# Cross-attention and mixture of experts: values and scores of later batches in the slots of the idle matmuls, one bias product, statistics shared by two engines

### What does this kernel compute?

```python
x = x + (softmax(layernorm(x) @ ctx.T / sqrt(128)) @ ctx) @ W_out.T + b_out
n = layernorm(x)
probs = softmax(n @ router_w.T)              # 16 experts, the best 4 kept
gate = zeros.at[top4].add(top4_probs)
shared = gelu(n @ shared_up) @ shared_down   # hidden 2 x 64
routed = (gelu(n @ routed_up) * gate) @ routed_down   # hidden 16 x 64
out = x + shared + routed
```

### What does the change do?

- `center_mat` is made on ScalarE instead of GpSimd. The centred keys of batches 1 to 3 (`center_other_keys`), one product for the bias of all three (`bias_of_values`, instead of one for each) and the values of batches 1 to 3 stand around the first transposes and `attend(0, 0)`, where `keep_warm(4)`, `(8)` and `(6)` stood. The bias is added on VectorE when the values are copied.
- `scores(1)` and `scores(2)` stand ahead of batch 0's token transposes (`scores(2)` was at g = 3). `up_half(1, 0)` stands ahead of `transpose_xn(0, 1)`.
- Half of batch 1's statistics is taken on VectorE, half on ScalarE. One power on GpSimd (`rstd_pair`) gives the second half of batch 0's scales after attention and all of batch 1's before it, 6 columns.
- `head_max(1)` and `head_bias(1)` stand ahead of `normalize(0, 1)`, and the copy of batch 0's second token half stands between batch 1's exponentials on ScalarE.
- `up_high` and `up_low`, two slices ahead of the loop and one at g = 2 and 3, are at g = 1, 2, 3 and at g = 1, 2, 4.

```diff
-UP_LAST = (2, 3)
-SCORES = (-1, 3, 12)
+UP_HIGH = (1, 2, 3)
+UP_LOW = (1, 2, 4)
+SCORES = (-1, -1, 12)
...
-        value_ps = [gb_ps[1], gb_ps[1]]
+        value_ps = [gb_ps[1], down_ps]
...
+            def rstd_pair():
+                half = J // 2
+                pool.wait_ge(mv2_tiles, half)
+                nc.gpsimd.tensor_scalar(var_pair[:, 0:half], mv2[:, 0, 0:half, 1], EPS, 1.0, ...)
+                nc.gpsimd.tensor_tensor(rs_pair[:, 0:half], var_pair[:, 0:half], mhalf[:, 0:half], ALU.pow)
+                pool.wait_ge(mv1_tiles, tiles1(1) + half)
+                nc.gpsimd.tensor_scalar(var_pair[:, J:J + half], mv1[:, 1, 0:half, 1], EPS, float(D), ...)
+                pool.wait_ge(ssq_tiles, half)
+                nc.gpsimd.tensor_scalar(var_pair[:, J + half:], ssq[:, half:], D * EPS, 1.0, ...)
+                pool.wait_ge(mv2_tiles, J)
+                nc.gpsimd.tensor_scalar(var_pair[:, half:J], mv2[:, 0, half:, 1], EPS, 1.0, ...)
+                nc.gpsimd.tensor_tensor(rs_pair[:, half:], var_pair[:, half:], mhalf[:, half:], ALU.pow)
             rstd1(0)
-            nc.gpsimd.tensor_tensor(center_mat[:, :], ident, mean_mat[:, :], ALU.subtract)
-            rstd2(0)
-            rstd1_of_squares(1)
+            rstd_pair()
...
                     for j in share:                      # softmax_exp, ScalarE
+                        if b == 1 and j == J // 2:
+                            copy_xnT(0, 1)
...
+            center_matrix()
             softmax_exp(0)
             copy_logits(0)
+            copy_centered()
             copy_probT(0)
             means_of_tokens(1)                           # now of half the tokens
             squares_of_tokens(1)                         # now of half the tokens
-            nc.scalar.copy(kc_rest[:, :], rest_ps[:, 0:(B - 1) * W_KEYS])
-            copy_xnT(0)                                  # with up_high(0), up_high(1) inside
+            copy_xnT(0, 0)
             softmax_exp(1)
...
-                if g == UP_LAST[0]:
-                    up_high(2)
+                if g in UP_HIGH:
+                    up_high(UP_HIGH.index(g))
...
+            values(slice(0, 1), 1)                       # VectorE
+            copy_first_probT()
             denominator(0, 0)
-            copy_first_probT()
-            values(slice(0, 1), 1)
             denominator(0, 1)
+            stats1_of_half()
             for i in range(2):
                 attention_out(0, i)
                 stats2(0, i)
             normalize(0, 0)
+            head_max(1)
+            head_bias(1)
             normalize(0, 1)
-            attention_head(1)
+            router_logits(0)
             values(slice(1, B), 2)
-            router_logits(0)
             router_top(0)
             router_gate(0)
             denominator(1)
-            up_low(0)
-            up_low(1)
...
-                if g == UP_LAST[1]:
-                    up_low(2)
+                if g in UP_LOW:
+                    up_low(UP_LOW.index(g))
...
             project_router()                             # TensorE
-            project_values(range(0, 1))
-            keep_warm(8)
+            project_first_values()
+            transpose_prob(0, 0)
+            bias_of_values()
+            project_values(1)
+            project_values(2)
             attend(0, 0)
             transpose_prob(0, 1)
-            keep_warm(6)
+            project_values(3)
             attend(0, 1)
-            center_other_keys()
-            project_values(range(1, B))
+            scores(1)
+            scores(2)
             transpose_xn(0, 0)
-            scores(1)
-            transpose_xn(0, 1)
             up_half(0, 0)
+            up_half(1, 0)
+            transpose_xn(0, 1)
             up(0)
```

More of the change, by code:

```diff
@@ L74, in upto, with tiles1 @@
     return b + 2
+def tiles1(b):
+    return (0, J, J + J // 2, 2 * J + J // 2)[b]
 def finished_batch(g):
@@ L136, in xattn_moe_kernel @@
         down_f = sb("down_f", [P, C, D])
-        kc_rest = sb("kc_rest", [P, (B - 1) * W_KEYS])
+        kc_rest = sb("kc_rest", [P, (B - 1) * W_KEYS + W_TOK])
+        value_bias = kc_rest[0:KEYS, (B - 1) * W_KEYS:]
         vproj = sb("vproj", [KEYS, B, W_TOK])
-        mhalf = sb("mhalf", [P, J])
+        mhalf = sb("mhalf", [P, 2 * J])
         bn1 = sb("bn1", [P, B, J, 6])
@@ L143, in xattn_moe_kernel @@
         rs1 = sb("rs1", [P, B, J])
+        var_pair = sb("var_pair", [P, 2 * J])
+        rs_pair = sb("rs_pair", [P, 2 * J])
         nmax = sb("nmax", [P, B, J])
@@ L152, in xattn_moe_kernel, with rs1_of, rs2_of @@
         result = sb("result", [P, B, J, D])
+        def rs1_of(b):
+            return rs_pair[:, J:] if b == 1 else rs1[:, b, :]
+        def rs2_of(b):
+            return rs2[:, b, :] if b else rs_pair[:, 0:J]
         bn2 = sb("bn2", [P, B, J, 6])
@@ L214, in xattn_moe_kernel @@
             "const_ready", "kbar_done", "kc_ready", "vproj_done", "vproj_ready"))
+        var_pair_ready, rs_pair_ready = sem("var_pair_ready"), sem("rs_pair_ready")
         center_ready, kcrest_done, kcrest_ready = map(sem, ("center_ready", "kcrest_done", "kcrest_ready"))
@@ L285, in _ @@
             pool.wait_ge(const_ready, 3)
[L287 to L294, removed]
@@ L296, in rstd1 @@
             def rstd1(b):
                 for i, share in enumerate(shares(b)):
[L298 to L307, removed]
@@ L309, in rstd2 @@
-            def rstd2(b):
-                for i, share in enumerate(shares(b)):
-                    rstd(b, share, mv2, var2, rs2, mv2_tiles, var2_ready, rs2_ready,
-                         upto(b) if b else i + 1, 1.0)
-            rstd1(0)
-            pool.wait_ge(ld_weights, 16)
-            pool.wait_ge(mean_ready, 1)
-            nc.gpsimd.tensor_tensor(center_mat[:, :], ident, mean_mat[:, :], ALU.subtract).then_inc(center_ready, 1)
-            rstd2(0)
-            rstd1_of_squares(1)
+                    t = slice(share.start, share.stop)
@@ new lines, in rstd1 @@
+                    n = i + 1 if b == 0 else b + 1
+                    pool.wait_ge(mv1_tiles, tiles1(b) + t.stop)
+                    nc.gpsimd.tensor_scalar(var1[:, b, t], mv1[:, b, t, 1], EPS, float(D),
+                                            ALU.add, ALU.mult).then_inc(var1_ready, 1)
+                    pool.wait_ge(var1_ready, n)
+                    nc.gpsimd.tensor_tensor(rs1[:, b, t], var1[:, b, t], mhalf[:, t], ALU.pow).then_inc(rs1_ready, 1)
+            def rstd2(b):
+                pool.wait_ge(mv2_tiles, J * (b + 1))
+                nc.gpsimd.tensor_scalar(var2[:, b, :], mv2[:, b, :, 1], EPS, 1.0,
+                                        ALU.add, ALU.mult).then_inc(var2_ready, 1)
+                pool.wait_ge(var2_ready, b)
+                nc.gpsimd.tensor_tensor(rs2[:, b, :], var2[:, b, :], mhalf[:, 0:J], ALU.pow).then_inc(rs2_ready, 1)
@@ new lines, in rstd_pair @@
+            def rstd_pair():
+                half = J // 2
+                pool.wait_ge(mv2_tiles, half)
+                nc.gpsimd.tensor_scalar(var_pair[:, 0:half], mv2[:, 0, 0:half, 1], EPS, 1.0,
+                                        ALU.add, ALU.mult).then_inc(var_pair_ready, 1)
+                pool.wait_ge(var_pair_ready, 1)
+                nc.gpsimd.tensor_tensor(rs_pair[:, 0:half], var_pair[:, 0:half], mhalf[:, 0:half],
+                                        ALU.pow).then_inc(rs_pair_ready, 1)
+                pool.wait_ge(mv1_tiles, tiles1(1) + half)
+                nc.gpsimd.tensor_scalar(var_pair[:, J:J + half], mv1[:, 1, 0:half, 1], EPS, float(D),
+                                        ALU.add, ALU.mult).then_inc(var_pair_ready, 1)
+                pool.wait_ge(ssq_tiles, half)
+                nc.gpsimd.tensor_scalar(var_pair[:, J + half:], ssq[:, half:], D * EPS, 1.0,
+                                        ALU.add, ALU.mult).then_inc(var_pair_ready, 1)
+                pool.wait_ge(mv2_tiles, J)
+                nc.gpsimd.tensor_scalar(var_pair[:, half:J], mv2[:, 0, half:, 1], EPS, 1.0,
+                                        ALU.add, ALU.mult).then_inc(var_pair_ready, 1)
+                pool.wait_ge(var_pair_ready, 4)
+                nc.gpsimd.tensor_tensor(rs_pair[:, half:], var_pair[:, half:], mhalf[:, half:],
+                                        ALU.pow).then_inc(rs_pair_ready, 1)
@@ L335, in softmax_exp @@
                     for j in share:
+                        if b == 1 and j == J // 2:
+                            copy_xnT(0, 1)
                         nc.scalar.activation(prob[:, b, j, :], tiles(score_ps[b][i], W_KEYS)[:, j, 0:KEYS], ACT.Exp,
-                                             bias=nbias[:, b, j:j + 1], scale=rs1[:, b, j:j + 1],
+                                             bias=nbias[:, b, j:j + 1], scale=rs1_of(b)[:, j:j + 1],
                                              accum_out=den[:, b, j:j + 1]).then_inc(prob_tiles, 1)
@@ L349, in means_of_tokens @@
                 act.wait_ge(ld_pair[b - 1], 16)
```

(100 more changed lines are left out.)

### What did one profiled run look like?

The page is one execution under the profiler, slowest core; times in us unless marked ns, Lnnn a source line. Parts: engine busy times, 40 slices in busy tenths (PEclk is TensorE's granted clock), DMA queues, the critical chain, the costliest instruction groups (busy, mean ns, idle before and its releaser), DMA issues.

```text
span 88.0 us, 1698 instructions
## 1 busy us (share of the span) xinstructions
PE 83.1 (94%) x578; PEld 71.5 (81%) x578; DVE 61.2 (70%) x237; ACT 47.5 (54%) x114; POOL 11.8 (13%) x29
## 2 busy tenths in 40 slices
PE   5999999999999699999999999999999999999980
PEld 5996787676766599997799999978999998799970
DVE  0286878978999998869779956899797334735040
ACT  5017788997338896222259995233599352252000
POOL 2072164000405000315000000050000000000000
PEclk9999999999999999999999999999999999999999
DMA  2999950000000000000300000003000000300003
GB/s 26 337 325 413 422 206 7 4 0 0 0 0 4 0 7 0 0 0 0 119 0 4 0 7 0 0 0 119 0 0 0 7 0 0 119 0 0 0 0 119
DMA packets 2167, 4.94 MB, mean 56 GB/s; under 512 B 240, under 2 KB 880, under 8 KB 2160
## 3 DMA queue, kind: packets, MB, share of 16 engines
q1 hardware_dynamic: 2016, 4.79, 15.0%
q10 hardware_dynamic: 144, 0.07, 0.3%
HBM read 3.80 MB, written 1.05 MB: 55 GB/s over the span
## 4 chain that ended last, share of the span: by engine, by line
PE 79%; DVE 15%; ACT 1%; issue 1%
PE down L756 26%; PE down L767 5%; PE up L739 4%; PE up L740 4%; PE up L741 4%; DVE gated_r L642 3%; PE gb L672 3%; PE bank_c L756 3%; PE bank_c L693 3%; DVE result L576 2%; PE bank_a L741 2%; PE bank_a L739 2%; PE bank_a L740 2%; PE bank_b L701 2%; PE gb L712 2%; PE gb L756 2%
## 5 line engine op out<-in xcount | busy, mean ns | idle before, releaser
L756 PEld LDWEIGHTS down<-down_f,gated_r 128*128 128x128 f32 x208 | 27.5, 191 | 3.3 <-issue 1.0
L756 PE MATMUL down<-down_f,gated_r 128*128 128x128 f32 x208 | 28.3, 274 | 0.0
L642 DVE TENSOR_TENSOR gated_r<-act_r,gb 128x512 f32<-128x512 f32 x32 | 21.5, 679 | 8.8 <-ACT act_r L429 8.3
L429 ACT ACTIVATE act_r<-up 128x512 f32<-128x512 f32 x23 | 13.4, 597 | 14.6 <-PE up L741 13.0
L429 ACT ACTIVATE act_r<-bank_a 128x512 f32<-128x512 f32 x12 | 7.2, 599 | 7.4 <-PE bank_a L741 6.5
L739 PE MATMUL up<-xn_hi,up_hi 128*128 128x512 f32 x18 | 8.6, 477 | 0.7 <-DVE xn_lo L516 0.7
L294 POOL TENSOR_TENSOR rs<-var,mhalf 128x4 f32<-128x4 f32 (+1 forms) x9 | 7.9, 873 | 0.8
L291 POOL TENSOR_SCALAR var<-mv 128x4 f32<-128x4 f32 (+1 forms) x9 | 1.8, 196 | 45.9 <-DVE mv L445 45.8
L741 PE MATMUL up<-xn_hi,up_lo 128*128 128x512 f32 x18 | 7.1, 394 | 0.0
L740 PE MATMUL up<-xn_lo,up_hi 128*128 128x512 f32 x18 | 7.1, 394 | 0.0
L767 PE MATMUL down<-warm 128*128 128x128 bf16 x55 | 5.4, 268 | 1.0 <-DVE warm L599 1.0
(11 more groups left out here) (129 smaller groups left out, 151.0 us busy)
## 6 DMA issues: line engine op xcount, KB each, us to landing
pair_sb<-pairs_dram SPq DMA_DIRECT2D x3, 544.0 KB, 6.7
out_dram<-result SPq DMA_DIRECT2D x3, 256.0 KB, 2.0
up_f<-upT_dram SPq DMA_DIRECT2D x1, 576.0 KB, 5.9
down_f<-downT_dram SPq DMA_DIRECT2D x1, 576.0 KB, 7.7
first_sb<-first_dram SPq DMA_DIRECT2D x1, 334.5 KB, 3.1
xT_sb<-xT_dram SPq DMA_DIRECT2D x1, 256.0 KB, 3.3
weights_sb<-weights_dram SPq DMA_DIRECT2D x1, 200.5 KB, 3.3
rest_sb<-rest_dram SPq DMA_DIRECT2D x1, 139.5 KB, 4.1
```

The costliest lines, as they stand in the source:

```text
L429: nc.scalar.activation(act_r[:, g % N_ACT, :], up_bank[g][:, :], ACT.Gelu).then_inc(act_chunks, 1)
L642: nc.vector.tensor_tensor(gated_r[:, r % N_GATED, :], act_r[:, g % N_ACT, :], gb_ps[g // C % 2][:, :], ALU.mult).then_inc(gated_chunks, 1)
L756: mm = nc.tensor.matmul(sum_ps(b, j), source(g)[:, j * P:(j + 1) * P], down_f[:, c, :], start=c == 0 and (b == B - 1 or j == 0), stop=c == ...
```

### How long did it take before?

| | |
|---|---|
| time, median of 3 runs | 90.37 us (90.22 to 90.80) |
| the profiled execution | 89.82 us, span 88.0 us |
| TensorE matmul busy | 83.1 us (94%) |
| VectorE busy | 61.2 us (70%) |
| ScalarE busy | 47.5 us (54%) |
| GpSimd busy | 11.8 us (13%) |
| granted clock of TensorE | 1.00 |
| chain that ended last | PE 79%, DVE 15% |
| TensorE's largest waits | 1.0 us for the zeros of `keep_warm`, 0.7 us (`up(9)`) for `xn_lo` |
| TensorE busy, 18 to 30 us | 11.43 of 12.00 us |
| TensorE busy, 30 to 50 and 50 to 70 us | 19.64 and 19.92 of 20.00 us |

### What was expected?

VectorE's chain of waits to batch 1's `xn_lo`, which releases `up(9)`, bounds the kernel: first product at 19.65 plus 11.1 us puts `xn_lo` at 30.75 against 30.14, 0.6 us longer, so 90.9 us, range 89.9 to 91.6.

### Faster or slower?

The kernel now needs 0.93% more time.

The changed kernel took 90.92 us (median of 22 runs, 90.33 to 92.19), the kernel before 90.02 us in the same sessions (22 runs, 89.63 to 90.83): ratio 1.0093, 95% interval 1.0070 to 1.0115, or 0.6 to 1.0 us slower. The run of 92.19 us counts as a slow one and is left out of the ratio. The profiled execution after took 90.53 us, its span 88.7 us at a granted clock of 1.00.

What follows compares the result with a forecast made beforehand.

Steps and rivals of the forecast that it cites:

- Only the start of `up(9)` counts: TensorE is nearly dense from `up(9)`, after a 0.74 us wait for batch 1's `xn_lo`, so the end moves with it.
- the matmuls ahead of it only lengthen its wait: TensorE ahead of `up(9)`: saved or advanced matmuls (two bias products, two batches' scores) only lengthen the wait for `xn_lo`.
- Two slices of `up_low` moved from idle time into the chain: VectorE: two slices (1.00 us) move behind the first gated product, making the stretch to `xn_lo` about 11.1 us.
- A slice of `up_high` ahead of the second Gelu: ScalarE: a 0.5 us slice before the second Gelu, which ends at about 19.65 us, where the first gated product starts.
- the 0.5 and 2.05 us counted: ScalarE: `copy_xnT(0,1)` adds 0.3 and its wait 0.2 us; 2.05 us from 17.6 to the second Gelu's end.
- The merged power: GpSimd: 6 columns take about 1.3 us, from 12.29 to 13.6, so batch 1's exponentials start near 13.8, not 14.67.
- The table load: Ahead of the first product: might overlap with power and copies better than their rows say; product at 18.5 gives 89.9 us.
- Batch 2's scores: TensorE ahead of `up(9)`: among the advanced matmuls said only to lengthen the wait there, with no gain in time.

### Why was the prediction right?

The forecast was 0.6 us slower, 90.9 us. Measured were 90.92 us and a ratio of 1.0093 (1.0070 to 1.0115) to the kernel before, whose own median was 90.02 us in the 22 runs beside it and 90.37 us in the three that the forecast counted from. So the mechanism held, but the exact agreement of the total is luck: the growth between the medians was 0.9 us and not 0.6 (0.6 to 1.0 by the interval), and the base was 0.35 us lower than the one counted from. In the profiled executions the growth up to `up(9)`, counted from ScalarE's copy of batch 0's first token half, was 18.05 - 17.44 = 0.61 us, as forecast.

**The main cause.** The change moved the conversion of the expert weights to high and low parts (`up_high` on ScalarE, `up_low` on VectorE) from ahead of the chunk loop into it, onto the chain that leads to batch 1's `xn_lo`, for which TensorE waits before it enters a nearly dense stretch with `up(9)`, the first `up` matmul of batch 1. Moving these conversions alone in the kernel before made it 1.0103 times as long (1.0065 to 1.0142), as much as the whole change within the intervals (1.0093); putting them alone back into the changed kernel gave 0.9954 (0.9915 to 0.9992), faster than before. The other parts of the change, taken together, save time, and the conversions cost more than that: counted from the same copy, `up(9)` came 0.87 us later with the conversions alone moved, 0.28 us earlier with the rest alone changed, and 0.61 us later with both.

**Only the start of `up(9)` counts: right; the matmuls ahead of it only lengthen its wait: not wholly.** From its start to the end of the span were 57.7 us before, 57.8 after, and 57.8 to 57.9 in four variants. Its wait grew from 0.74 to 1.20 us while 1.4 us of TensorE's busy time was taken out. But before the change the chain of waits ran on TensorE up to 20.58 us, so matmuls taken out in front of that can also bring the VectorE chain forward, and those of batch 2's scores did, by 0.39 us in one execution (below).

**Two slices of `up_low` moved from idle time into the chain: right.** Before, they stood at 18.23 us, where VectorE had nothing else to do until the first product of a Gelu with the gates; after, VectorE was idle there for 1.63 us. The stretch from that product to the end of `xn_lo` was forecast at 11.1 us and took 11.06 us; before it was 10.4 us, with one slice and 0.2 us of waiting inside. With the ScalarE conversions back and the VectorE ones left in the loop it took 11.05 us, unchanged, and with both back `up(9)` came another 0.48 us earlier.

**A slice of `up_high` ahead of the second Gelu: right.** The first product was forecast at 19.65 us and came at 19.71 us (19.69 before): the exponentials gained 0.65 us, the copy that now stands among them and its wait took back 0.4 us, and the slice 0.4 us more, so that the second Gelu began 0.18 us later than before. Two small errors cancel in the 19.65: the exponentials started at 14.02 us and not near 13.8, and the copy and the steps behind it took less than the 0.5 and 2.05 us counted. The product began only 0.02 us later, since before it had waited for the spread gates and not for the Gelu. With the ScalarE conversions alone put back, the product came 0.40 us earlier, `up(9)` 0.41 us earlier, and the kernel's ratio was 1.0012 (0.9975 to 1.0048). The Trainium skill, PSUM — Partial Sum Buffer, section Engine vs sequencer instructions, states that the queues of ScalarE, VectorE and GpSimd are strict FIFO; the trace agrees, with VectorE idle for 1.63 us in front of the product while the first `up_low` slice, whose high part was cast by 19.18 us, stood behind it and began only at 20.32 us.

**The merged power: right in size.** From 0.70 us for 2 columns and 1.01 us for 4, the forecast took 1.3 us for 6; it took 1.32 us. It finished at 13.72 us, where the two separate ones had finished at 12.99 and 14.37 us: batch 1's exponentials came earlier and batch 0's second token half later.

**The table load.** It took 1.28 us, and the Gelu started 0.01 us behind it (load from 16.41, Gelu at 17.70 us). The Trainium skill, ScalarE: Activation LUTs, section What ACT_TABLE_LOAD costs, gives 1283 ns for the load, with which the trace agrees, and some 1380 ns for a drain besides, of which this trace shows none: from the end of the last exponential at 16.39 us to the Gelu were 1.31 us in all.

**What the forecast didn't see.** Batch 2's scores, taken out of the loop, were counted as worth nothing, since TensorE has slack before `up(9)`. In the one execution profiled with them alone back in the loop the gates were spread 0.89 us later, the first product started 0.39 us later and `up(9)` 0.39 us later. The two times of that kernel at a granted clock of 1.00, 90.89 and 91.08 us, don't settle it beside the 90.92 us of the changed kernel. The term is no part of the sum because in the changed kernel the Gelu, and not the spread gates, releases the product: the sum was right on the condition that the scores were gone from there. Slack at the wait is no slack everywhere ahead of it: TensorE also feeds the VectorE chain that ends the wait.

**What stays open.** The spans of the two profiled executions differ by 0.7 us, the lowest times by 0.7 us (89.63 and 90.33) and the medians by 0.9 us. The executions of one kernel spread over 1.2 us before and, but for one run of 92.19 us, over 1.1 us after, so the change has not made the spread clearly wider. One source of it lies in front, where the programs agree: eight products of zeros took 0.61 us in the profiled execution of the kernel before, 0.79 us in the changed kernel's and 1.06 us in that of the kernel before with the conversions alone moved, and in this last one the work behind them came 0.6 us later. A second is a load: VectorE now needs batch 1's tokens at 8.2 us, where ScalarE needed them at 9.5 us before; in one profiled variant it waited 0.35 us for them, in three others that need them as early (the changed kernel's among them) not at all. How often either happens, and whether that makes the 0.9 of the medians out of the 0.6 of the chain, no run tested.

### What carries over to other kernels?

Work that fills the idle time ahead of a wait is free only where it stands: behind the wait it is paid on every engine of the chain, here with 0.87 us for some 1.4 us of moved work (one slice on ScalarE, two on VectorE), since the rest fell into short waits for the gates and the attention. When a change shortens the front of a kernel, find the one event from which the rest is dense, follow its release back through each in-order queue, and move helpers only to places where that queue would wait anyway. Then test each mover alone: here one part cost about 1.0% and the others together gave about 0.5%, and the time of the whole, 0.9% longer, hid the gain. A profiled execution of each variant, counted from one event ahead of the edit, then shows each part's share where a few timed runs spread too wide.

### What did the runs show of the hardware?

GpSimd's elementwise power grew by a constant amount per column of 128 partitions: 0.70 us for 2, 1.01 for 4 and 1.32 for 6, so 0.155 us for each and 0.39 us fixed. One instruction for 6 columns thus saves 0.39 us of engine time over two, and makes the first result wait for the last.

Matmuls of one shape ran at two paces while the profile's granted clock was 1.00: the same eight products of zeros, near 4.5 us, took 0.61 us in three of six profiled executions, and 0.76, 0.79 and 1.06 us in the others. Why one execution reaches the faster pace later than another, the runs don't show.

The load of the Gelu's table took 1.28 us and exposed 1.31 us between the last exponential and the first Gelu.
